# Half of the value projection moved between the first maxima chunks, and query parts stored by one transfer

## The diff under test

Sixteen of the 32 value tiles stay in front of the maxima. The other sixteen are cut into their two halves of the contraction, and one half is issued after each of the 32 chunks of the first two units. ScalarE copies all value tiles and router scores out of PSUM without a bias; the value bias is added by GpSimd when it fills a unit's values, the router's bias by one VectorE addition. The choice of experts moves behind the second unit's maxima, the rank matmuls behind the second score slot of unit 0. The query buffers in DRAM have the part as their outer dimension, so that one transfer stores both parts of eight heads in place of two transfers; the keys are stored as before.

```diff
+V_FIRST = 16
+STORES = (1, 1, PARTS, PARTS)
-        q_parts = nc.dram_tensor("q_parts", (H, PARTS, D, S), F16).ap()
+        q_parts = nc.dram_tensor("q_parts", (PARTS, H, D, S), F16).ap()
...
+            def store_queries(dst, src, nc_, mt, signal):
+                sp.dma_start(dst[:, 8 * mt:8 * mt + 8, :, bass.ds(nc_ * 512, 512)].rearrange("a h d s -> (h d) a s"),
+                             src[:, mt, :, :]).then_inc(signal, 16)
+
             def store_parts(nc_, mt):
-                dst = (q_parts, q_parts, k_parts, k_parts)[mt]
-                h0 = 8 * (mt % 2)
                 wait_alone(sp, part2_ready, 4 * nc_ + mt + 1, sp_turns)
-                for part in range(PARTS):
-                    sp.dma_start(dst[h0:h0 + 8, part, :, bass.ds(nc_ * 512, 512)],
-                                 qk_stage[:, mt, part, :]).then_inc(stored[mt], 16)
+                if mt < 2:
+                    store_queries(q_parts, qk_stage, nc_, mt, stored[mt])
+                else:
+                    for part in range(PARTS):
+                        sp.dma_start(k_parts[8 * mt - 16:8 * mt - 8, part, :, bass.ds(nc_ * 512, 512)],
+                                     qk_stage[:, mt, part, :]).then_inc(stored[mt], 16)
 
             def store_tiles(nc_, mt):
                 wait_alone(sp, q_turned, 2 * nc_ + mt + 1, sp_turns)
-                for part in range(PARTS):
-                    sp.dma_start(q_tiles[8 * mt:8 * mt + 8, part, :, bass.ds(nc_ * 512, 512)],
-                                 q_turn[:, mt, part, :]).then_inc(turn_stored[mt], 16)
+                store_queries(q_tiles, q_turn, nc_, mt, turn_stored[mt])
...
-            def value_tile(kt):
-                wait(pe, tr_copied, kt // 2 + 1)
-                wait(pe, v_copied, kt - 2)
-                for k in range(KH):
-                    last = nc.tensor.matmul(st[:, kt % STBUFS, 0:E + N_EXPERTS], xnT[:, k, kt * P:(kt + 1) * P],
-                                            wvr_sb[:, k, :], start=(k == 0), stop=(k == KH - 1))
-                last.then_inc(v_ready, 1)
+            def value_half(kt, k):
+                if k == 0:
+                    wait(pe, tr_copied, kt // 2 + 1)
+                    wait(pe, v_copied, kt - 2)
+                ins = nc.tensor.matmul(st[:, kt % STBUFS, 0:E + N_EXPERTS], xnT[:, k, kt * P:(kt + 1) * P],
+                                       wvr_sb[:, k, :], start=(k == 0), stop=(k == KH - 1), skip_group_check=True)
+                if k == KH - 1:
+                    ins.then_inc(v_ready, 1)
...
-            for kt in range(TILES):
-                value_tile(kt)
+            for kt in range(V_FIRST):
+                for k in range(KH):
+                    value_half(kt, k)
...
                     if maxima:
                         max_scores(s, t, j)
+                    if not exp and j % 2:
+                        value_half(V_FIRST + (CHUNKS * t + j // 2) // KH, j // 2 % KH)
+                    if isinstance(s, int) and s == 0 and j == 1:
+                        rank_tokens()
...
             step(-1, 0, exp=False, prev=False)
 
-            pe.wait_ge(one_hot_ready, 1)
-            oh = one_hot[:, :, :].rearrange("p t e -> p (t e)")
-            nc.tensor.matmul(pv[:, 0:KT * N_EXPERTS], before[:, :], oh, start=True, stop=True)
-            nc.tensor.matmul(pv[:, KT * N_EXPERTS:], ones[:, :], oh, start=True, stop=True).then_inc(ranks_ready, 1)
+            step(-1, 1, exp=False, prev=False)
             pe.wait_ge(v_copied, TILES)
-            step(-1, 1, exp=False, prev=False)
...
+            for kt in range(TILES):
+                act.wait_ge(v_ready, kt + 1)
+                b = st[:, kt % STBUFS, :]
+                nc.scalar.activation(v_all[:, :, kt, :], b[:, 0:E].rearrange("p (h d) -> p h d", h=H), ACT.Copy)
+                nc.scalar.activation(scores[:, kt, :], b[:, E:E + N_EXPERTS], ACT.Copy).then_inc(v_copied, 1)
...
-            dve.wait_ge(w_loaded, W_LOADS * 16)
-            for kt in range(TILES):
-                dve.wait_ge(v_ready, kt + 1)
-                b = st[:, kt % STBUFS, :]
-                nc.vector.tensor_tensor(v_all[:, :, kt, :], b[:, 0:E].rearrange("p (h d) -> p h d", h=H),
-                                        bvr_sb[:, 0:E].rearrange("p (h d) -> p h d", h=H), ALU.add)
-                nc.vector.tensor_tensor(scores[:, kt, :], b[:, E:E + N_EXPERTS], bvr_sb[:, E:E + N_EXPERTS], ALU.add).then_inc(v_copied, 1)
...
             step(-1, 0)
-            dve.wait_ge(ranks_ready, 1)
-            nc.vector.tensor_copy(ranks[:, :, :, :].rearrange("p a t e -> p (a t e)"), pv[:, :]).then_inc(ranks_copied, 1)
             step(-1, 1)
-            dve.wait_ge(ranks_copied, 1)
-            step(0, 0, between={6: sum_tiles})
+            choose_experts()
+            step(0, 0, between={2: copy_ranks, 6: sum_tiles})
...
             def values(u, to):
 
+                if isinstance(u, int) and u == 0:
+                    pool.wait_ge(v_copied, TILES)
                 wait_alone(pool, pv_done, NBATCH * (u - 1), pool_turns)
-                nc.gpsimd.tensor_copy(v_unit[:, to, :, 0:D], v_all[:, bass.ds((u >> 3) & 15, 1), :, :].rearrange("p h k d -> p (h k) d")).then_inc(v_unit_ready, 1)
+                head = u >> 3 if isinstance(u, int) else (u >> 3) & 15
+                nc.gpsimd.tensor_tensor(v_unit[:, to, :, 0:D], v_all[:, bass.ds(head, 1), :, :].rearrange("p h k d -> p (h k) d"),
+                                        bvr_sb[:, bass.ds(head * D, D)].unsqueeze(1).to_broadcast([P, KT, D]),
+                                        ALU.add).then_inc(v_unit_ready, 1)
```

More of the change, by code:

```diff
@@ L88, in sem @@
             return ctx.enter_context(nc.semaphore(name))
-        q_parts = nc.dram_tensor("q_parts", (H, PARTS, D, S), F16).ap()
+        q_parts = nc.dram_tensor("q_parts", (PARTS, H, D, S), F16).ap()
         k_parts = nc.dram_tensor("k_parts", (H, PARTS, D, S), F16).ap()
-        q_tiles = nc.dram_tensor("q_tiles", (H, PARTS, D, S), F16).ap()
+        q_tiles = nc.dram_tensor("q_tiles", (PARTS, H, D, S), F16).ap()
         o_rows = nc.dram_tensor("o_rows", (H, D, S), F32).ap()
@@ L339, in _ @@
             for n in range(4):
-                wait(sp, stored[n], S // 512 * PARTS * DMA)
+                wait(sp, stored[n], S // 512 * STORES[n] * DMA)
             for n in range(2):
-                wait(sp, turn_stored[n], S // 512 * PARTS * DMA)
+                wait(sp, turn_stored[n], S // 512 * DMA)
             def load_unit(u, t, row, signal):
@@ L350, in load_unit @@
                 k_src = k_parts[bass.ds(head, 1), :, :, :].rearrange("h a d s -> (h a d) s")
-                q_src = (q_parts if row else q_tiles)[bass.ds(head, 1), :, :, bass.ds(block_no * QB, QB)]
+                q_src = (q_parts if row else q_tiles)[:, bass.ds(head, 1), :, bass.ds(block_no * QB, QB)]
                 sp.dma_start(keys[row:row + 2 * D, t, :], k_src[0:2 * D, :]).then_inc(signal, 16)
@@ L354, in load_unit @@
                 sp.dma_start(queries[row:row + 2 * D, t, :],
-                             q_src[:, 0:1, :, :].rearrange("h a d s -> (h a) d s").to_broadcast([2, D, QB])).then_inc(signal, 16)
+                             q_src[0:1, :, :, :].rearrange("a h d s -> (a h) d s").to_broadcast([2, D, QB])).then_inc(signal, 16)
                 sp.dma_start(queries[row + 2 * D:row + 3 * D, t, :],
-                             q_src[:, 1:2, :, :].rearrange("h a d s -> (h a d) s")).then_inc(signal, 16)
+                             q_src[1:2, :, :, :].rearrange("a h d s -> (a h d) s")).then_inc(signal, 16)
             for u in range(2):
@@ L562, in pv_last, with rank_tokens @@
                         pv_cols(t, b, max(lo - at, 0), min(hi - at, QB))
+            def rank_tokens():
+                pe.wait_ge(one_hot_ready, 1)
+                oh = one_hot[:, :, :].rearrange("p t e -> p (t e)")
+                nc.tensor.matmul(pv[:, 0:KT * N_EXPERTS], before[:, :], oh, start=True, stop=True)
+                nc.tensor.matmul(pv[:, KT * N_EXPERTS:], ones[:, :], oh, start=True, stop=True).then_inc(ranks_ready, 1)
             def step(i, t, maxima=True, exp=True, prev=True):
@@ L688, in qk_item @@
                                      scale=qk_scale[:, mt:mt + 1]).then_inc(qk_f32_ready, 1)
-                wait(act, stored[mt], DMA * PARTS * c)
+                wait(act, stored[mt], DMA * STORES[mt] * c)
                 if mt < 2:
@@ L823, in over_rows, with choose_experts, copy_ranks @@
                 return a.unsqueeze(1).to_broadcast([P, n, N_EXPERTS])
[L826 to L831, removed]
+            def choose_experts():
+                dve.wait_ge(w_loaded, W_LOADS * 16)
+                dve.wait_ge(v_copied, TILES)
+                chained(nc.vector.tensor_tensor(scores[:, :, :], scores[:, :, :], over_rows(bvr_sb[:, E:E + N_EXPERTS], KT), ALU.add))
+                chained(nc.vector.tensor_reduce(top[:, :], scores[:, :, :], axis=X_AXIS, op=ALU.max))
```

(11 more changed lines are left out.)

## What the kernel has to compute

```python
# x: (1, 4096, 256); 16 heads of 16; 8 experts, hidden size 1024
xn = layernorm(x)
qkv = (xn @ Wqkv + bqkv).reshape(1, 4096, 16, 48)
q, k, v = qkv[..., :16], qkv[..., 16:32], qkv[..., 32:]
attn = softmax(einsum('bqhd,bkhd->bhqk', q, k) / 4)
a = einsum('bhqk,bkhd->bqhd', attn, v).reshape(1, 4096, 256) @ Wout + bout
e = argmax(xn @ wr + br)                      # one expert for each token
f = gelu(xn @ w1[e] + b1[e]) @ w2[e] + b2[e]
return x + a + f
```

## Baseline

| | |
|---|---|
| time, median of 3 | 2990.14 us (2989.12 to 2992.44) |
| profiled execution: time, span | 2988.69 us, 2986.9 us |
| PE, DVE, ACT, POOL busy | 96%, 84%, 79%, 34% |
| chain that ended last | PE 91%, DVE 3%, issue 2%, SPq 2%, DMA 1% |
| chunk_max, L835, mean of one | 1218 ns |
| v_unit<-v_all copy on POOL, L970, 128x512, mean of one | 610 ns |
| o_pairs add on POOL, L1011, 128x256, mean of one | 731 ns |
| granted clock, 135 to 145 us; 150 to 185 us; 1000 to 1200 us | 1.00; 0.50; 1.00 |
| DMA share, 80 to 120 us | 0.51 |

### One profiled run, no edit

One profiled execution on the slowest core, in us unless ns is written; L12 is line 12 of the kernel. 1 busy time (PEld: TensorE's weight loads), 2 busy tenths in 40 slices (PEclk: granted clock), 3 DMA queues, 4 the chain that ended last, 5 costly groups with the idle time before them and its releaser, 6 DMA issues.

```text
span 2986.9 us, 101830 instructions
## 1 busy us (share of the span) xinstructions
PE 2862.4 (96%) x26610; PEld 1135.1 (38%) x26610; DVE 2523.0 (84%) x2535; ACT 2370.3 (79%) x4498; POOL 1015.1 (34%) x2872
## 2 busy tenths in 40 slices
PE   6789999999999999999999999999999999899998
PEld 3412333333333333333333333333333333288887
DVE  5499999999999999999999999999999999421111
ACT  4338999999999999999999999999999999812222
POOL 1113333333333333333333333333333333324443
PEclk9969999999999999999999999999999999999999
DMA  6412333333333332333332333333333333265564
GB/s 200 130 28 61 63 63 63 63 61 61 63 63 63 61 62 62 63 63 63 64 64 63 63 63 63 63 63 63 63 63 63 63 63 63 63 232 206 200 203 147
DMA packets 315807, 250.84 MB, mean 84 GB/s; under 512 B 250098, under 2 KB 291320, under 8 KB 297592
## 3 DMA queue, kind: packets, MB, share of 16 engines
q1 hardware_dynamic: 308122, 234.10, 32.7%
q0 software_dynamic: 7648, 16.29, 1.8%
HBM read 186.77 MB, written 31.24 MB: 73 GB/s over the span
## 4 chain that ended last, share of the span: by engine, by line
PE 91%; DVE 3%; issue 2%; SPq 2%; DMA 1%; POOL 0%; ACT 0%; POOLq 0%; DVEq 0%; ACTq 0%
PE pv L549 38%; PE st L522 36%; PE ring L632 5%; PE st L643 5%; PE ring L531 3%; DVE chunk_max L835 2%; SPq L325 1%; PE ring L608 1%; PE st L465 1%; SPq L331 1%; DVE stats L774 0%; DMA b_sb<-b 0%; PE st L621 0%; DMA wide<-o_rows 0%; PE ring L475 0%
## 5 line engine op out<-in xcount | busy, mean ns | idle before, releaser
L835 DVE TENSOR_REDUCE chunk_max<-ring 128x1 f32<-128x1024 f32 x2048 | 2377.0, 1218 | 29.3 <-PE ring L531 12.9
L714 ACT ACTIVATE big<-st 128x512 f32<-128x512 f32 x4096 | 2184.6, 599 | 257.3 <-PE st L522 184.0
L549 PE MATMUL pv<-big,v_unit 128*32 128x256 f32 x16384 | 1284.9, 391 | 32.3 <-ACT pv_sb L707 31.8
L531 PE MATMUL ring<-keys,queries 48*128 48x512 f16 x4096 | 1279.6, 386 | 14.3 <-DVE chunk_max L835 12.5
L522 PE MATMUL st<-queries,keys 51*128 51x512 f16 x4096 | 1268.2, 381 | 11.8 <-issue 11.2
L522 PEld LDWEIGHTS st<-queries,keys 51*128 51x128 f16 x4096 | 333.2, 93 | 989.5 <-issue 884.6
L549 PEld LDWEIGHTS pv<-big,v_unit 128*32 128x32 f32 x16384 | 339.7, 108 | 618.0 <-issue 608.0
L1011 POOL TENSOR_TENSOR o_pairs<-o_in 128x256 f32<-128x256 f32 x128 | 93.5, 731 | 863.5 <-DMA o_in<-pv_sb 863.5
L531 PEld LDWEIGHTS ring<-keys,queries 48*128 48x128 f16 x4096 | 342.1, 93 | 94.5 <-issue 48.6
L734 ACT ACTIVATE big<-ring,b_sb 128x256 f32<-128x256 f32 x184 | 77.1, 471 | 242.1 <-PE ring L632 242.1
L632 PE MATMUL ring<-v_unit,v_all 128*128 128x256 f32 x736 | 162.8, 379 | 1.3 <-DMA b_sb<-b 0.8
(11 more groups left out here) (101 smaller groups left out, 948.8 us busy)
## 6 DMA issues: line engine op xcount, KB each, us to landing
keys<-k_parts SPq DMA_DIRECT2D x256, 256.0 KB
v_all<-w SPq DMA_DIRECT2D x46, 1024.0 KB, 6.9
keys<-k_parts SPq DMA_DIRECT2D x256, 128.0 KB
o_in<-pv_sb SPq DMA_DIRECT2D x1024, 32.0 KB
queries<-max_parts SPq DMA_DIRECT2D x384, 1.0 KB
x_sb<-x SPq DMA_DIRECT2D x4, 1024.0 KB, 9.8
xn_rows<-wide SPq DMA_DIRECT2D x4, 1024.0 KB, 4.6
q_parts<-wide SPq DMA_DIRECT2D x32, 128.0 KB
```

Source lines behind the costliest of these rows:

```text
L531: ins = nc.tensor.matmul(ring[:, c % 2, half, :], queries[0:SPLIT_ROWS, t, qt * P:(qt + 1) * P], keys[0:SPLIT_ROWS, t, kc * KCHUNK + half ...
L549: last = nc.tensor.matmul(pv[c:c + VCOL, lo:hi], v_unit[:, t, j, :], probs[:, j % PBUFS, lo:hi], start=(j < 4 and lo == 0), stop=(j >= KT ...
L714: nc.scalar.activation(probs[:, j % PBUFS, :], st[:, j % STBUFS, :], ACT.Exp, scale=0.25).then_inc(st_taken, 1)
L835: nc.vector.tensor_reduce(chunk_max[:, t, c // NKC, c % NKC:c % NKC + 1], ring[:, c % 2, :, :].rearrange("p a b -> p (a b)"), axis=X_AXIS, ...
```

## Forecast, written ahead of the run

SyncE's queue, TensorE's value tiles and VectorE's maxima bound the kernel in turn. Maxima 24 us earlier, less 3 for the choice of experts and 1 for slow first chunks, gave 20 us: 2970 us, 8 in 10 between 2961 and 2982.

## On the chip

The edit saved 1.0% of the run time.

| | before | after |
|---|---|---|
| time, median | 2990.27 us (2989.12 to 2992.44, 4 runs) | 2959.75 us (2957.92 to 2960.6, 4 runs) |
| profiled execution: time, span | 2988.69, 2986.9 us | 2957.92, 2956.1 us |
| mean granted clock | 0.985 | 0.991 |

The ratio is 0.9896, 95% interval [0.9879, 0.9913]: faster by 30.5 us, or 1.0%. The predicted 2970 us was 10 us too high, and its range (2961 to 2982) missed the time by 1.3 us.

A forecast was written before the change was run, and what follows sets the result against it.

The forecast's parts named there:

- What paces the projection: In the projection, SyncE's queue was said to set the pace, one round of twelve stores each 10.1 us.
- The price of a merged store: On SyncE's queue, one store of 256 pieces takes 1.1 us where two took 1.6; some 12 us saved in seven rounds.
- The start of the maxima: On VectorE, the maxima begin when the keys land, near 121 us in place of 145: 24 us won.
- The halves hide under the chunks: In the maxima, a chunk with a value half needs 1.0 us of TensorE at full clock, under VectorE's 1.17.
- Given back: Taken off the 24 us won: about 3 us for the choice of experts, 1 us for slow first chunks.
- The clock as a danger: In the maxima, TensorE staying at 0.50 needs 1.9 us a chunk, 24 us more over 32; chance 1 in 10.
- GpSimd's addition: In GpSimd's values step, about 0.8 us longer; if 0.3 us reached each of 128 units, 38 us added, 3008 us.

The follow-up runs named there:

- choice in pieces: The changed kernel with the choice of experts cut into three pieces, ahead of chunks 1, 2 and 3 beside unit 0; 2960.96 us, ratio 0.9893.
- all tiles in front: The changed kernel with all 32 value tiles ahead of the maxima and none between the chunks; 2974.59 us, ratio 0.9948.

## Review

### Why the prediction was right in direction and too small

The main cause of the 30.5 us is that the first maxima begin 36.7 us earlier, at 108.4 us in place of 145.1. The runs, one profiled execution of each, divide this into three parts. The store part by itself, in front of the old order, gave 18.8 us: 9.6 for the layout of the query buffers (seen alone), 9.2 for merging the two transfers. Sixteen value tiles taken from the front gave 14.0 us (measured by putting them back). The rest, 3.9 us, is left for the choice of experts no longer ahead and for ScalarE's copies. Then 5.9 us are given back, which leaves 30.8, the difference of the spans. In time the store part alone brought 21.9 us.

- **What paces the projection.** The prediction took it for the issue of twelve stores in SyncE's queue, one round each 10.1 us. That was right: in the kernel before the queue waits for nothing from 46 to 110 us.
- **The price of a merged store.** This is the step that failed. The prediction priced it by its number of pieces (runs of 1 KB), 1.1 us for 256 of them, by a line through a store of 1024 pieces at 3.7 us and one of 128 at 0.7 us. The 3.7 us were misread: they are a third of a row of 11.11 us that spans three stores and the time between them, and one such store holds the queue for 0.36 to 0.41 us. What counted was the layout of the destination, which the prediction left out of its price. A query store of 128 pieces held the queue for 0.62 us in the old layout and 0.33 in the new one, and the merged one of 256 pieces held it for 0.37 us, or 0.52 us with the steps around it. With the new layout alone a round took 8.2 us, and with the merge 6.8 to 6.9; the prediction's 1.7 us saved would have left 8.4. Then TensorE's own matmuls set the pace: the chain from 38.5 to 93.6 us is the queries' and keys' projection alone. The last store left at 98.9 us, where 112 was forecast.
- **The start of the maxima.** Forecast 121 us, when the keys land, with the sixteen tiles done at 116; measured 108.4. TensorE went from its last front tile into the ring matmuls without a pause, but it was close to a tie. The changed kernel issued its first load at 101.71 us and began the ring matmuls at 107.75, 6.0 us later. With the choice in pieces, where TensorE did wait 0.77 us for the loads, the same distance was 6.0 us too (107.23 to 113.26). So sixteen tiles were about the right number for these stores, and the prediction had not worked that out.
- **The halves hide under the chunks.** Right. A chunk took 1.18 us with a value half beside it and the same without one.
- **Given back.** Forecast 4 us, 3 for the choice of experts and 1 for slow first chunks; measured 5.9 us, for another reason in part. With the stores merged, the rest of the change but the tiles' new place lengthened the way to unit 3's maxima by 6.1 us (90.9 to 97.0), more than the 3.9 us that it won in front. The choice stops TensorE for 2.70 us, and the clock is 0.50 behind it beyond 170 us. In a run with the same code from there on, with only the query stores split again, the clock was back at 1.00 in the window from 165 to 170 us, 6 us after the choice, and the way to unit 3's maxima was 4.4 us shorter (93.3 against 97.7 us). Cutting the choice into pieces showed no gain (2960.96 us, spread over 11.7 us).
- **The clock as a danger.** The prediction gave 1 in 10 to TensorE staying at half clock, 1.9 us a chunk, with nearly all of the gain lost. In the changed kernel it did not happen. With the store part undone it did: 7.15 us without work ahead of the maxima, a clock of 0.50 through all of them, 2.14 us for each chunk, and 3013.60 us, 19.9 us slower than before the change. That the changed kernel escaped this is owed to the faster stores, and in part to luck, since the prediction had TensorE wait 5 us for the keys (116 to 121) and gave that wait no weight for the clock. Moving the value tiles gained where TensorE waited at most 0.77 us for the loads, and lost where it waited 7.15; nothing between was run. The two parts therefore don't add up: 21.9 us gained by the stores alone, 19.9 us lost by the moved values alone, and 30.5 us gained by both.
- **GpSimd's addition.** It was named as the strongest way to a slower kernel. The step became 0.66 us longer for each of 128 units (610 to 1270 ns) and cost nothing there: from unit 3's maxima on the lead stays at 30.8 us to the end.

### What to carry to other kernels

Price a transfer by rows of the same form, not by its number of pieces, and take the time of one instruction and not a share of a merged row, which holds the waits too. Where a queue of transfers sets the pace, try a layout in which the destination is one long row of equal steps: here that alone made a store 0.29 us cheaper on the queue. When work is taken away from in front of a wait, ask what the engine does until the wait ends; if TensorE pauses for several microseconds, what was meant to hide beside it may be paid at half clock. Measure the parts of a change against each other: here one part alone is slower than nothing, and needs the other to pay.

### What the runs showed of the hardware

- On SyncE's queue one store of 128 KB with 8 heads outermost took 0.61 to 0.82 us (median 0.62), with the DMA engines idle or busy; one of 128 KB with 128 rows outermost took 0.33 us, one of 256 KB 0.37 us, and one of 1 MB 0.36 to 0.41 us. One after the other, with the steps between, they took 0.7 to 0.9 us (8 heads), 0.5 us and 0.52 us.
- TensorE was granted 0.50 for some 70 us while its rows show it busy in every microsecond (the maxima of the kernel with the old stores and moved values). Matmuls of float16 and float32 alternate there without a gap, and the clock did not come back; the same mixture kept a clock of 1.00 in the changed kernel, where it began with it. Value tiles alone did bring it back, in the kernel before (0.72 from 115 to 120 us, 1.00 from 120).
- The clock can also fall in the transposes, in some executions of the same kernel. In the profiled execution of the kernel with the choice in pieces it was 0.50 from 30 to 40 us, and the projection began at 43.07 us; in the changed kernel it began at 38.40 us. Windows of the former:

```profile
30.00:35.00 5.00, 5.00 (x25) 5.00 (x25) 4.83 (x18) 3.99 (x8) 0.00 (x0) 0.50 0.53 177
35.00:40.00 5.00, 5.00 (x25) 5.00 (x26) 0.46 (x3) 1.20 (x2) 0.00 (x0) 0.50 0.74 247
```

These 4.7 us are near the distance of about 6 us between the two clusters of times of some kernels (2971 and 2977 us with all tiles in front, with mean clocks of 0.985 to 0.986 and of 0.983; 2988 to 2990 and 2993 to 2995 us before); that this is their cause was not tested.
